# First mixture of experts: all experts for every row, or only the chosen pairs in 39 register-addressed blocks

**Profiler page.** One profiled execution on the slowest core, in us unless ns is written; L12 is line 12 of the kernel. 1 busy time (PEld: TensorE's weight loads), 2 busy tenths in 40 slices (PEclk: granted clock), 3 DMA queues, 4 the chain that ended last, 5 costly groups with the idle time before them and its releaser, 6 DMA issues. The chain is left out here.

```text
span 757.0 us, 15058 instructions
## 1 busy us (share of the span) xinstructions
PE 687.4 (91%) x4697; PEld 560.5 (74%) x4697; DVE 482.0 (64%) x1877; ACT 336.9 (44%) x958; POOL 216.6 (29%) x384
## 2 busy tenths in 40 slices
PE   2979999999999999979999999978898798999997
PEld 2757676767676767658888888956666587888886
DVE  2566565656565656556776767578844777576764
ACT  2656666666666666632333322256533222223221
POOL 4344434343434343410201113013454333000000
PEclk9999999999999999989999999989999799999999
DMA  8014000000000000000000001010000000000000
GB/s 226 13 44 118 18 6 16 5 18 3 20 1 20 1 14 1 16 1 1 14 15 15 14 0 43 1 57 0 2 1 1 0 1 1 15 1 14 0 16 15
DMA packets 17468, 14.49 MB, mean 19 GB/s; under 512 B 1624, under 2 KB 14480, under 8 KB 17424
## 3 DMA queue, kind: packets, MB, share of 16 engines
q1 hardware_dynamic: 14880, 12.62, 5.8%
q10 hardware_dynamic: 2544, 1.31, 0.6%
HBM read 12.88 MB, written 1.05 MB: 18 GB/s over the span
## 5 line engine op out<-in xcount | busy, mean ns | idle before, releaser
L427 ACT ACTIVATE ARENA<-ARENA,NEGM 128x128 f32<-128x128 f32 (+1 forms) x256 | 114.1, 447 | 101.7 <-DVE NEGM L516 101.7
L558 POOL TENSOR_SCALAR ARENA<-ARENA,RCP 128x128 f32<-128x128 f32 (+1 forms) x256 | 106.0, 433 | 177.1 <-DVE RCP L538 177.1
L848 PEld LDWEIGHTS bank<-W2S,ARENA 128*128 128x128 f32 x1024 | 123.3, 192 | 4.8
L848 PE MATMUL bank<-W2S,ARENA 128*128 128x128 f32 x1024 | 125.0, 276 | 0.0
L802 DVE SCALAR_TENSOR_TENSOR ARENA<-bank,WSL,ARENA 128x128 f32<-128x128 f32 x240 | 67.6, 344 | 49.9 <-PE bank L848 49.8
L833 PE MATMUL bank<-XTHI,SPLITS 128*128 128x512 f32 (+1 forms) x256 | 91.3, 419 | 7.8 <-DVE ARENA L750 7.8
L516 DVE CUSTOM_DVE_ANT_0 ARENA<-bank,MB 128x128 f32<-128x128 f32 (+1 forms) x256 | 75.6, 350 | 16.9 <-PE bank L265 16.6
L906 ACT ACTIVATE ARENA<-bank,COLS 128x512 f32<-128x512 f32 x64 | 44.0, 688 | 95.2 <-PE bank L833 94.9
L906 ACT ACTIVATE ARENA<-bank 128x512 f32<-128x512 f32 x64 | 38.3, 598 | 106.6 <-PE bank L833 104.9
L538 DVE RECIPROCAL RCP<-RSUM 128x4 f32<-128x4 f32 x64 | 11.4, 178 | 92.4 <-ACT ARENA L427 91.0
L244 PEld LDWEIGHTS bank<-SPLITS 128*128 128x128 f32 x384 | 49.9, 190 | 21.1 <-issue 20.8
(11 more groups left out here) (177 smaller groups left out, 1217.2 us busy)
## 6 DMA issues: line engine op xcount, KB each, us to landing
W1RAW<-in_L_ffn_W SPq DMA_DIRECT2D x8, 256.0 KB, 2.6
CS<-in_ctx SPq DMA_DIRECT2D x8, 128.0 KB, 2.8
X<-in_x ACTq DMA_DIRECT2D x4, 256.0 KB, 10.9
W1RAW<-in_L_ffn_w_gate SPq DMA_DIRECT2D x8, 128.0 KB, 2.0
W1RAW<-in_L_ffn_w_up SPq DMA_DIRECT2D x8, 128.0 KB, 2.2
out_x<-X SPq DMA_DIRECT2D x4, 256.0 KB, 2.3
RAW<-in_L_xattn_Wq SPq DMA_DIRECT2D x2, 256.0 KB, 6.5
RAW<-in_L_xattn_Wk SPq DMA_DIRECT2D x2, 256.0 KB, 7.9
```

The source lines that it names most:

```text
L427: act.activation(SP[k][:, c:c + w], SP[k][:, c:c + w], ACT.Exp, bias=NEGM[k][:, i:i + 1], scale=-1.0, accum_out=RSUM[k][:, i:i + 1]).then_ ...
L558: last = pool.tensor_scalar(SP[k][:, c:c + w], SP[k][:, c:c + w], RCP[k][:, i:i + 1], 1.0, ALU.mult, ALU.mult)
L848: l = pe.matmul(P[4 + e % 2][:, t * D:(t + 1) * D], HT[e % 2][:, j, t * T:(t + 1) * T], W2S[m][:, (2 * e + j) * D:(2 * e + j + 1) * D], st ...
```

**Timings so far.**

- time, median of 3: 759.59 us (759.45 to 760.94)
- the profiled execution: its own time: 759.0 us
- its span in the profile: 757.0 us
- TensorE matmul busy: 687.4 us (91%)
- VectorE busy: 482.0 us (64%)
- ScalarE busy: 336.9 us (44%)
- GpSimd busy: 216.6 us (29%)
- mean granted TensorE clock, share of full: 0.982

**Reference program.**

```python
x = x + jnp.tanh(g_xattn[0]) * _L0_xattn_ref(_layernorm(x), ctx_1024, ctx_1024, ...)
x = x + jnp.tanh(g_ffn[0]) * _L0_ffn_ref(_layernorm(x), W1, b1, W2, b2, Wr, br)

def _L0_ffn_ref(x, W1, b1, W2, b2, Wr, br):      # D = 128, H = 256, E = 8, K = 2
    logits = xf @ Wr + br
    topk_val, topk_idx = jax.lax.top_k(logits, K)
    scores = jax.nn.softmax(topk_val, axis=-1)
    h = jnp.einsum('nd,edh->enh', xf, W1) + b1[:, None, :]
    a, g = jnp.split(h, 2, axis=-1)
    act = jax.nn.silu(a) * g
    out_e = jnp.einsum('enh,ehd->end', act, W2) + b2[:, None, :]
    gathered = jnp.take_along_axis(out_e.transpose(1, 0, 2), topk_idx[:, :, None], axis=1)
    out = jnp.sum(gathered * scores[:, :, None], axis=1)
```

**Change tried.** While a batch is in attention, the rows of the batch before it are routed: normalised, their logits taken, the two experts chosen, and their rank within each expert counted by two small products with a triangle and a matrix of ones. GpSimd then writes each row twice to a table in DRAM, at the slot of its expert and rank, with its gate weight and its index (four indirect DMAs per batch). The table is first filled with zeros and with an index that is out of bounds. A table of blocks (39 of 128 rows, enough for 4096 pairs with each expert's last block partly empty) says for each block its expert and its place; the first 16 are listed from six batches, the other 23 once the last batch is routed. The first mixture is then a loop over the 39 blocks: a transfer brings the block at an address read from the table into a register; TensorE transposes it, multiplies it with the weights of the expert whose number it loads from the table, adds the bias by one more product, transposes the activation and multiplies down; VectorE scales by the gate weight; and GpSimd scatters the 128 answers to DRAM by index. When all are stored, the two answers of each row are loaded back and added to X. The second mixture's weights are now prepared by GpSimd during the decoder.

```diff
+BLK = 128
+CAP = B * N
+EB = CAP // BLK
+NB1 = 16
+NB = (2 * B * N + E * (BLK - 1)) // BLK
+NB2 = NB - NB1
+SPARE = 8
+SKIP = 1 << 30
+XBUF, YBUF = 8, 4
...
+                if hp == 3 and not first:
+                    dve_stats(dve, X, (b - 1) * QB, QB, G_ATT + b - 1, (s("tail_done"), b))
+                if hp == 4 and not first:
+                    dve_route_rows(dve, b - 1)
+                if hp == 6 and not first:
+                    dve_route_choice(dve, b - 1, bV)
+                if hp == 7 and not first:
+                    dve_route_slots(dve, b - 1, bV)
+                if hp == 5 and not first:
+                    dve_bias_rows(dve, b - 1)
+                if final and hp == 0:
+                    dve_table_counts(dve, 0, bV)
+                if final and hp == 1:
+                    dve_table(dve, 0)
                 if first and hp == 3:
                     dve.wait_ge(s("x_loaded"), 16 * (CHUNKS - 1))
...
                 if hp == 6 and not first:
-                    pool_rstd(pool, (b - 1) * QB, QB, CHUNKS + b - 1)
+                    pool_route_weight(pool, b - 1)
+                if hp == 7 and not first:
+                    pool_route_scatter(pool, b - 1)
...
+        def dve_route_rows(dve, r):
+            dve.wait_ge(s("rstd_ready"), G_ATT + r + 1)
+            dve.wait_ge(s("xg_done"), 16 + 16 * 2 * QB * r)
+            for t in range(QB):
+                dve.tensor_scalar(PAY[:, t, :, 0:D], X[:, ds(r * N + t * D, D)].unsqueeze(1).to_broadcast([128, 2, D]),
+                                  MV[:, ds(r * QB + t, 1), 0:1].rearrange("p a c -> p (a c)"),
+                                  RSTD[:, ds(r * QB + t, 1)], ALU.subtract, ALU.mult)
+            dve.tensor_copy(PAY[:, :, :, D + 1:D + 2].bitcast(i32), IDXC[:, ds(r * QB, QB), :].unsqueeze(3)
+                            ).then_inc(s("pay_ready"), 1)
...
+        def pe_route_logits(pe, r, bank):
+            pe.wait_ge(s("xr_done"), r + 1)
+            for t in range(QB):
+                l = pe.matmul(bank[:, t * E:(t + 1) * E], XNT[:, t * T:(t + 1) * T], WRF[:, 0:E], start=True, stop=True)
+            l.then_inc(s("lr_ready"), 1)
+        def pe_route_ranks(pe, r, bank):
+            pe.wait_ge(s("route_chain"), r * RC + CHOSEN)
+            pe.matmul(bank[:, 32:32 + QB * E], BEFORE[:, :], SELM[:, :, :].rearrange("p t e -> p (t e)"), start=True, stop=False)
+            pe.matmul(bank[:, 32:32 + QB * E], ONES[:, :], CARRY[:, 0:QB, :].rearrange("p t e -> p (t e)"), start=False, stop=True
+                      ).then_inc(s("rk_ready"), 1)
+        def pe_counts(pe, k, bank):
+            pe.matmul(bank[:, 64:64 + E], ONES[:, :], CARRY[:, QB, :], start=True, stop=True).then_inc(s("cnt_ready"), 1)
...
+            then(dve.tensor_reduce(RV0[0][:, :], lg, AX.X, ALU.max))
+            then(dve.tensor_tensor(first, lg, over(RV0[0]), ALU.is_equal))
+            then(dve.tensor_tensor(first, first, rank, ALU.mult))
+            then(dve.tensor_reduce(RV0[1][:, :], first, AX.X, ALU.max))
...
+            dve.wait_ge(s("rk_ready"), r + 1)
+            dve.tensor_tensor(POS[0][:, :, :], bank[:, 32:32 + QB * E].rearrange("p (t e) -> p t e", e=E),
+                              EBASE[:, :].unsqueeze(1).to_broadcast(full), ALU.add).then_inc(s("rk_done"), 1)
+            dve.wait_ge(s("rk_done"), ONE + r + 1)
+            for w in range(2):
+                then(dve.tensor_tensor(POS[1 + w][:, :, :], RT0[w][:, :, :], POS[0][:, :, :], ALU.mult))
+                then(dve.tensor_reduce(PFL[:, :, w:w + 1].rearrange("p t a -> p (t a)"), POS[1 + w][:, :, :], AX.X, ALU.add))
...
+        def pool_route_scatter(pool, r):
+            waits_alone(pool, s("fill_done"), (s("route_chain"), (r + 1) * RC), at=16)
+            for t in range(QB):
+                for w in range(2):
+                    pool.indirect_dma_start(out=XG, out_offset=bass.IndirectOffsetOnAxis(PIDX[:, t, w:w + 1].bitcast(u32), 0),
+                                            in_=PAY[:, t, w, :], in_offset=None).then_inc(s("xg_done"), 16)
+        def dve_bias_rows(dve, e):
+            waits_alone(dve, s("bias_zero"), (s("bias_loaded"), 64 * (e + 1)), at=5)
+            c1, c2 = ds(e * 2 * H, 2 * H), ds(e * D, D)
+            dve.tensor_copy(BIAS1[0:33, c1], STG[0:33, 0:2 * H])
+            dve.tensor_copy(BIAS2[0:33, c2], STG[0:33, 2 * H:640]).then_inc(s("bias_lo"), 1)
+            waits_alone(dve, s("bias_zero"), (s("bias_lo"), 2 * e + 1), at=5)
+            dve.tensor_tensor(BIAS1[32:33, c1], STG[32:33, 0:2 * H], BIAS1[32:33, c1].bitcast(f32), ALU.subtract)
+            dve.tensor_tensor(BIAS2[32:33, c2], STG[32:33, 2 * H:640], BIAS2[32:33, c2].bitcast(f32), ALU.subtract
+                              ).then_inc(s("bias_lo"), 1)
...
+        def block_loads(sp):
+            for i in range(NB):
+                if i == 0:
+                    sp.wait_ge(s("table_chain"), TC)
+                    sp.wait_ge(s("xg_done"), 16 + 16 * 2 * QB * 6)
+                if i == NB1:
+                    sp.wait_ge(s("table_chain"), 2 * TC)
+                    sp.wait_ge(s("xg_done"), 16 + 16 * 2 * QB * B)
+                g = sp.value_load(TG[0:1, i:i + 1], min_val=0, max_val=E * EB + SPARE - 1)
+                if i >= XBUF:
+                    sp.wait_ge(s(f"y_stored{i % YBUF}"), 16 * ((i - XBUF) // YBUF + 1))
+                sp.dma_start(XB[i % XBUF], XG[ds(g * BLK, BLK), :]).then_inc(s(f"xb_loaded{i % XBUF}"), 16)
+        def answer_loads(sp):
+            for k in range(YBUF):
+                sp.wait_ge(s(f"y_stored{k}"), 16 * len(range(k, NB, YBUF)))
+            for k in range(CHUNKS):
+                for w in range(2):
+                    if w == 1 and k >= 2:
+                        sp.wait_ge(s("m0_chunk_done"), ONE + 2 * k - 2)
+                    sp.dma_start(YL[w][k].rearrange("p (t d) -> p t d", d=D),
+                                 YD[w * CAP + k * W:w * CAP + (k + 1) * W, :].rearrange("(t p) d -> p t d", p=128)
+                                 ).then_inc(s(f"y_loaded{k}"), 16)
+        bU, bX, bH, bY, bR = (P[2], P[3]), (P[0], P[1]), (P[4], P[5]), P[6], P[7]
+        def pe_block_x(pe, i):
+            pe.wait_ge(s(f"xb_loaded{i % XBUF}"), 16 * (i // XBUF + 1))
+            at_least(pe, s("lo_done"), i - 1)
+            pe.transpose(bX[i % 2][:, 0:BLK], XB[i % XBUF][:, 0:D], ident[:, :]).then_inc(s("xt_ready"), 1)
+        def pe_block_up(pe, i, e):
+            pe.wait_ge(s("lo_done"), i + 1)
+            at_least(pe, s("act_done"), i - 1)
+            w = ds(e * 2 * H, 2 * H)
+            for k, (l_, r_) in enumerate(((XH, W1HI[0]), (XL, W1HI[0]), (XH, W1LO[0]))):
+                pe.matmul(bU[i % 2][:, :], l_[i % 2], r_[:, w], start=k == 0, stop=False)
+            pe.matmul(bU[i % 2][:, :], SEL, BIAS1[:, ds(e * 2 * H, 2 * H)], start=False, stop=True).then_inc(s("up_ready"), 1)
+        def pe_block_turn(pe, i):
+            pe.wait_ge(s("act_done"), i + 1)
+            at_least(pe, s("atc_done"), i - 1)
+            for j in range(2):
+                l = pe.transpose(bH[i % 2][:, j * BLK:(j + 1) * BLK], ACTB[i % 2][:, j * BLK:(j + 1) * BLK], ident[:, :])
+            l.then_inc(s("at_ready"), 1)
+        def pe_block_down(pe, i, e):
+            pe.wait_ge(s("atc_done"), i + 1)
+            at_least(pe, s("yo_done"), i)
+            pe.matmul(bY[:, 0:D], SEL, BIAS2[:, ds(e * D, D)], start=True, stop=False)
+            for j in range(2):
+                l = pe.matmul(bY[:, 0:D], ATC[i % 2][:, j * BLK:(j + 1) * BLK], W2S[0][:, ds(e * 2 * D + j * D, D)],
+                              start=False, stop=j == 1)
+            l.then_inc(s("yp_ready"), 1)
...
+            for i in range(NB + 2):
+                if 0 < i < NB:
+                    load(i + 1)
+                    pe_block_up(pe, i, expert[i])
+                if i + 2 < NB:
+                    pe_block_x(pe, i + 2)
+                if 1 <= i <= NB:
+                    pe_block_turn(pe, i - 1)
+                if i == 4:
+                    pe_route_transposed(pe, last, bR, 0)
+                if i == 5:
+                    pe_route_logits(pe, last, bR)
+                if i == 7:
+                    pe_route_ranks(pe, last, bR)
+                    pe_counts(pe, 2, bR)
+                if i >= 2:
+                    if i == 2:
+                        pe.wait_ge(s("ot_done"), B * PAIRS)
+                    pe_block_down(pe, i - 2, expert[i - 2])
...
+            def hi(i):
+                act.wait_ge(s("xt_ready"), i + 1)
+                at_least(act, s("up_ready"), i - 1)
+                act.activation(XH[i % 2], bX[i % 2][:, 0:BLK], ACT.Copy).then_inc(s("hi_done"), 1)
+            def silu(i):
+                act.wait_ge(s("up_ready"), i + 1)
+                at_least(act, s("act_done"), i - 1)
+                act.activation(SILU[i % 2], bU[i % 2][:, 0:H], ACT.Silu).then_inc(s("sil_done"), 1)
+            def turned(i):
+                act.wait_ge(s("at_ready"), i + 1)
```

(183 more changed lines are left out.)

291 lines of the change are left out of this document (198 added, 93 removed).

**Forecast.** TensorE was taken to bound the kernel where the change acts. The first mixture's saving of 78 us less costs of 47 us gave 31 us saved: 728 us predicted, range 698 to 768.

**After the run.** The kernel now needs 5.2% more time.

The changed kernel takes 798.7 us (793.2 to 800.3, four runs) against 759.5 us before: 1.052 times as long (95% interval 1.046 to 1.058). It is slower by 39 us where 31 us less was forecast, and it lies outside the range.

A forecast was written before the change was run, and what follows sets the result against it.

The forecast's parts named there:

- the cost of routing in the attention: Attention: some 40 VectorE steps of 0.20 us per batch, 8 us, plus four GpSimd scatters; 18 us charged over seven batches.
- The third: Attention: estimated share of the 8 us of VectorE routing steps per batch that lengthens it; 18 us in seven batches.
- The other terms of the sum: First mixture saves 78 us; costs are 7 us last batch's routing, 13 us DRAM round trip, 9 us start and weight preparation.
- The saving in the first mixture: First mixture: 160 us of TensorE-bound time shrinks to 82 us for 39 blocks, which saves 78 us.
- the last batch's routing: End of attention: the last batch's routing and the second block table form another chain, charged 7 us.
- the 2.1 that were allowed: First mixture, per block: 1.58 us of TensorE products and transposes plus 0.5 us for register loads, addresses and hand-overs.
- The round trip through DRAM: Before the decoder: last scatter, eight loads whose like land in 2.9 us, and the adds; 13 us allowed.
- the start and for weight preparation in the decoder: Kernel start and decoder: fill and constants, and the weight preparation moved into the decoder; 9 us allowed.
- The stated way to the other side: 39 blocks: each 128-row scatter holds GpSimd 3.5 us, blocks take 137 us, kernel 784 us; chance of slower overall 0.14.

**Why the prediction was wrong.**

**The main cause.** The routing steps lengthened the attention by 79 us (the first up product of the blocks starts at 408.9 us in place of 329.7), which is more than the 67 us by which the first mixture got shorter. Most of this comes from their place in VectorE's queue. In each pair of heads VectorE reduces the scores, ScalarE takes the exponentials, and VectorE waits for them to take a reciprocal; the next reduction comes behind that. What the change put between the reciprocal and the next reduction lengthened the period by about its own time: 3.0 us of bias rows by 2.94 us, with VectorE's wait for ScalarE behind them still 1.77 us, and 4.0 us of choosing experts by 4.2. With the statistics, row copies, bias rows and choice put into that wait, the same work on the same engines gave back 51 us: the kernel took 747.7 us, less than the 757.2 that the kernel before took beside it, and a batch took 41.0 us in place of 48.0. With the routing of seven batches and the bias rows left out, a batch took 38.2 us and the kernel 722.6. So of the 10.3 us that a batch had grown by, the place made up 7.

**The step that failed** was the cost of routing in the attention. The prediction counted 40 small VectorE steps, 8 us per batch beside 23.09 busy of 37.40, and charged a third of them, 18 us in all. The amount was right: VectorE's busy time per batch rose by 9 us. The third was wrong, because it holds only if two thirds of the steps run in VectorE's 14 us of idle time. Much of that time was the wait inside the loop, and the steps were not put into it. A batch went from 37.7 to 48.0 us, about one to one with what was added; six batches give 62 us, and the last one 15 more, together 77 of the 79 us. About half of the 15 are the counts and the first block table, for which the prediction charged nothing: with the routing left out the last batch still took 37.9 us, against 30.0 before. The other terms of the sum came out within 4 us each, so with 18 us for the attention the kernel would have been some 27 us faster, as an estimate from the stages. What could have been read beforehand is the order of the queue: in front of the reciprocal VectorE waited 91.0 us in total for the exponentials, and the diff placed the steps behind the reciprocal.

**The saving in the first mixture** was forecast as 160 us less 82 for the blocks and 7 for the last batch's routing, 71; measured 67.1, from the first up product to the last down product. That this is close is in part luck, for two misses cancel. A block in the undisturbed part takes 20/11 = 1.8 us, TensorE busy throughout, against the 2.1 that were allowed. The view of the answers' line in windows shows eleven answers in each:

```profile
460.00:480.00 20.00, 3.51 (x11) 1.00 0.24 64
480.00:500.00 20.00, 3.50 (x11) 1.00 0.21 57
```

What lies ahead of it is slower: from 420 to 460 us only 16 answers came in 40 us, while VectorE routed the last batch and built the second table, about 11 us beyond the later pace (16 answers at 1.8 us are 29 us). TensorE idled 5.4 of these 40 us, 2.3 of them in one wait for the choice of experts, at a granted clock of 0.91. At the later pace 39 blocks would take 71 us; the other 24 of the 95.5 are this stretch and the start and end of the loop, against the 7 that were charged.

**The round trip through DRAM and the rest.** 13 us were allowed before the decoder: the gap is 13.7 us against none before, with TensorE at 0.00 of 13.70 us. 9 us were allowed for the start and for weight preparation in the decoder: the attention begins at the same time (first projection at 16.0 us for 15.8), and the decoder takes 105.5 us for 94.1. TensorE's waits for VectorE's normalised rows, without the gap, grew there from 5.9 to 11.6 us. Whether the weights are the reason was not tried. The sum of gap and decoder, 25.1, is close to the 22 that were charged.

**The stated way to the other side**, that scatters of 3.5 us each, a figure that no row gave, bound the blocks, did not happen. The kernel came out slower by another way. A scatter of 128 rows held GpSimd for about 1 us (median 0.98 in the blocks, 0.96 in the attention), and with the scatters taken out of the attention the kernel still took 791.1 us, a batch 47.8. A routing scatter, 66,560 bytes, landed 2.4 us after its issue. The Trainium skill (DMA: Bandwidth & Descriptors, section "Anatomy of one DMA — SWDGE (gpsimd) path") fits DMAs issued by GpSimd with 2.0 us plus the bytes over 436 GB/s; for these bytes that is, as an estimate, 2.15 us, and the trace's 2.4 is near it.

**Contention and clock.** The fill of 8320 KB was issued at 59.9 us and landed 30.9 us later, beside batch 1; that batch took 48.6 us, the five behind it 47.5 to 48.2, so the fill explains about half a microsecond of the changed kernel. With the steps put into the wait it costs more, 43.0 us for 41.0, as the bias rows then wait 3.1 us for their load, which is issued behind the fill. TensorE's granted clock was 0.93 in a batch of the changed kernel, 0.96 with the steps put into the wait and 1.00 in the kernel before; it fell where TensorE had more idle time (busy 83, 92 and 94% of the batch). How much of the 79 us the lower clock adds by itself no run parts from the idle time that goes with it.

**What stays open.** With the steps put into the wait the attention is still 31 us longer than before (by the start of its last projection, 345.1 us for 314.5). The slot steps remain behind the reciprocal, the choice outlasts its wait, the counts and table remain in the last batch, and TensorE still waits 7.2 us in front of the first block for a GpSimd copy that stands behind four scatters; these could be placed further, but that was not tried.

**What to carry to other kernels.**

Idle time of an engine is room only where the new work can run inside the wait; find what the wait is for, and whether the work, in the queue's order, comes before that thing is started or after. In this loop of two engines, work put behind the wait cost its full time (the bias rows 2.94 us), and the same work put into the wait cost only what outlasted it (the bias rows nothing). When rows are routed so that less is computed, add up the bookkeeping per row at the place where it stands before counting the products that are saved.

**What the runs showed of the hardware that was not expected.**

One VectorE subtraction of 1 x 128 elements took 1.34 us in most batches of the changed kernel, and 0.28 us in all batches of the kernel that has the same steps in VectorE's wait for ScalarE. In the view of that line (ns min/median/max), the changed kernel and then the other:

```profile
L832 DVE TENSOR_TENSOR SPLITS<-WT,SPLITS x8: 273/1342/1346, 92.6 to 403.3; 1x128 f32 x6, 1x128 fp32r<-1x128 f32 x2
```

```profile
L832 DVE TENSOR_TENSOR SPLITS<-WT,SPLITS x8: 273/275/277, 91.1 to 358.0; 1x128 f32 x6, 1x128 fp32r<-1x128 f32 x2
```

In the changed kernel it starts at 285.86 and ends at 287.20 us, and GpSimd's timeline has a long subtraction with two SBUF inputs there, to 287.06 us:

```profile
285.37 1.69 POOL L672 TENSOR_TENSOR W1LO<-W1RAW,W1HI 128x512 f32 x1
```

VectorE's operation also has two SBUF inputs, and it ended just behind GpSimd's. In the other kernel the two do not overlap. The Trainium skill (SBUF — State Buffer, section "SBUF: two separate sides") says that VectorE with two SBUF inputs and a GpSimd operation that reads SBUF share a port pair that one holds for a whole instruction, while the other blocks; the trace agrees, with 1.1 us of waiting. It is part of the 2.94 us that the bias rows added to their pair. In the other kernel the collision moved on: there GpSimd's subtraction runs from 298.38 to 299.66 us beside a 128 x 16 step of the choice that has two SBUF inputs, which takes 0.72 us, from 298.96 to 299.68, in place of 0.17.
